# Grouped 5x5 convolutions as a polyphase filter on 16 TensorE tiles of 32x32

**Trace summary.** How to read it: one execution, slowest core, us unless ns; L and a number is a source line. 1 busy time by engine, 2 the same in 40 slices (tenths; PEclk the granted TensorE clock), 3 DMA queues, 4 the chain that set the end, 5 groups by cost and what they waited for, 6 DMA issues and landing times.

```text
span 609.2 us, 7664 instructions; the slowest of 8 cores (605.8 to 609.2 us)
## 1 busy us (share of the span) xinstructions
PE 571.9 (94%) x3044; PEld 332.9 (55%) x3044; DVE 445.4 (73%) x573; ACT 210.6 (35%) x356; POOL 20.5 (3%) x15
## 2 busy tenths in 40 slices
PE   0799999999999999999999759999999999999997
PEld 0344676666666667875544423454545555555563
DVE  4442677677667767663324949999999999999966
ACT  0310565665555565662204201421322222221000
POOL 0200000520000001000000000000000000000000
PEclk9999999999999999999999879999999999999999
DMA  8930200000000000000002850867067907680003
GB/s 235 281 139 2 103 1 2 34 1 1 1 0 2 1 1 1 0 1 2 0 1 47 201 125 1 186 146 196 15 141 153 220 0 157 137 185 2 1 0 138
DMA packets 14627, 43.56 MB, mean 72 GB/s; under 512 B 4608, under 2 KB 5376, under 8 KB 14208
## 3 DMA queue, kind: packets, MB, share of 16 engines
q1 hardware_dynamic: 13440, 40.98, 27.5%
q10 hardware_dynamic: 1152, 2.10, 0.9%
HBM read 14.42 MB, written 2.10 MB: 27 GB/s over the span
## 4 chain that ended last, share of the span: by engine, by line
PE 71%; DVE 17%; SPq 6%; DMA 3%; issue 2%; ACT 1%; POOL 0%; ACTq 0%; DVEq 0%
PE bank L480 10%; PE bank L501 10%; PE scores L617 9%; PE bank L490 8%; PE bank L529 8%; PE bank L591 7%; DVE side L956 6%; SPq L430 5%; DVE acc L956 5%; PE bank L518 5%; PE bank L471 5%; PE scores L633 4%; PE scores L650 2%; DMA u<-in_x 2%; PE bank L549 1%
## 5 line engine op out<-in xcount | busy, mean ns | idle before, releaser
L891 DVE TENSOR_REDUCE neg_max<-scores 128x1 f32<-128x1024 f32 x64 | 78.2, 1224 | 41.7 <-PE scores L617 40.1
L956 DVE SCALAR_TENSOR_TENSOR acc<-pad,dw_kv_sb,acc 128x1024 f32<-128x1024 f32 x80 | 102.1, 1277 | 6.3 <-ACT acc L659 6.3
L956 DVE SCALAR_TENSOR_TENSOR side<-pad,dw_kv_sb,side 128x1024 f32<-128x1024 f32 x72 | 91.9, 1276 | 0.0
L529 PE MATMUL bank<-x,w_sb 128*128 128x512 f32 x192 | 85.4, 595 | 2.2 <-ACT k_t L659 1.5
L659 ACT ACTIVATE probs<-scores,neg_max 128x1024 f32<-128x1024 f32 x64 | 71.4, 1116 | 38.6 <-DVE neg_max L891 36.8
L617 PE MATMUL scores<-k_st,q_st 128*128 128x512 f32 x256 | 80.1, 435 | 0.6 <-ACT probs L659 0.6
L490 PE MATMUL bank<-ident,probs 128*128 128x128 f32 x512 | 66.3, 272 | 0.5 <-DVE k_st L876 0.5
L490 PEld LDWEIGHTS bank<-ident,probs 128*128 128x128 f32 x512 | 59.3, 141 | 7.6 <-DVE k_st L876 0.7
L480 PE MATMUL bank<-u,wqk_sb 128*128 128x512 f32 x128 | 59.9, 616 | 3.3 <-ACT u L659 3.3
L501 PE MATMUL bank<-pt,vy 128*64 128x256 f32 x512 | 58.8, 382 | 0.6 <-DVE pt L896 0.6
L529 PEld LDWEIGHTS bank<-x,w_sb 128*128 128x128 f32 x192 | 35.4, 190 | 43.7 <-issue 41.6
(11 more groups left out here) (80 smaller groups left out, 502.3 us busy)
## 6 DMA issues: line engine op xcount, KB each, us to landing
kv_shifted<-pad SPq DMA_DIRECT2D x112, 144.0 KB, 3.3
shifted<-qpad SPq DMA_DIRECT2D x64, 153.0 KB, 3.4
w_sb<-in_w SPq DMA_DIRECT2D x4, 768.0 KB, 7.8
u<-in_x SPq DMA_DIRECT2D x4, 512.0 KB, 7.5
wqk_sb<-in_w0qk SPq DMA_DIRECT2D x4, 512.0 KB, 8.2
x<-in_x SPq DMA_DIRECT2D x1, 2048.0 KB, 12.7
wproj_sb<-in_wproj SPq DMA_DIRECT2D x1, 2048.0 KB, 18.5
out<-y ACTq DMA_DIRECT2D x8, 256.0 KB, 2.1
```

The costliest lines, as they stand in the source:

```text
L529: last = mm(b[:], w1_sb[:, k, t, :], x1[:, k, h * HALF:(h + 1) * HALF], start=(k == 0), stop=(k == CB - 1))
L891: v.tensor_reduce(neg_max[:, n % 4:n % 4 + 1], scores[n % 2][:], AX_X, ALU.max, negate=True)\
L956: v.scalar_tensor_tensor(dst, pads[d % 2][:, ty:ty + H, tx:tx + W], dw_kv_sb[:, d, taps[i]:taps[i] + 1], so_far, ALU.mult, ALU.add).then_i ...
```

**Starting point.**

| | before |
|---|---|
| time, median of 3 runs | 610.57 us (610.08 to 610.86) |
| the profiled execution: span on the slowest core | 609.2 us |
| TensorE busy | 571.9 us (94%) |
| TensorE weight loads | 332.9 us (55%) |
| VectorE busy | 445.4 us (73%) |
| ScalarE busy | 210.6 us (35%) |
| GpSimd busy | 20.5 us (3%) |
| TensorE's part of the chain that ended last | 71% |
| granted clock of the 8 cores | 0.988 to 0.997 |

**Task.**

```python
# x: (8, 512, 32, 32)
def _L1_conv_ref(x, w_qkv, w_dw, w_pw, w_proj):
    DIM, EPS, GROUPS_PW = 8, 1e-15, 192
    qkv = _conv(x, w_qkv)                                   # 1x1, 512 -> 1536 channels
    agg = _conv(_conv(qkv, w_dw, groups=w_dw.shape[0], pad=2),   # 5x5, each channel by itself
                w_pw, groups=GROUPS_PW)                     # 1x1 in groups of 8 channels
    qkv = jnp.concatenate([qkv, agg], axis=1)
    qkv = qkv.reshape(B, -1, 3 * DIM, H * W)                # 64 + 64 heads of 8 + 8 + 8 channels
    q = jax.nn.relu(qkv[:, :, :DIM])
    k = jax.nn.relu(qkv[:, :, DIM:2 * DIM])
    v = qkv[:, :, 2 * DIM:]
    v = jnp.pad(v, ((0, 0), (0, 0), (0, 1), (0, 0)), constant_values=1.0)
    vk = jnp.einsum('bhdn,bhen->bhde', v, k)
    out = jnp.einsum('bhde,bhen->bhdn', vk, q)
    out = out[:, :, :-1] / (out[:, :, -1:] + EPS)
    return x + _conv(out.reshape(B, -1, H, W), w_proj)      # 1x1, 1024 -> 512
```

**Patch.** A block of 128 channels, or "image", is now split into four phases (even and odd rows and columns) of 16x16 points with a border. A tile of the PE array takes 8 channels by 4 phases as its 32 rows and gives 8 outputs by 4 phases in its 32 columns; the 5x5 filter, with the pointwise weights in it, becomes 3x3 steps on the phases. So 16 tiles of 32x32 work on 16 groups of 8 channels, 256 columns each. This is done for q of all sets and for k, v of sets 2 and 4 (numbered 1 and 3 in the code), eight images. Their phases go out to device memory and come back with partitions rearranged (IMW, IMR); GpSimd multiplies the weights together during layer 0, and they take the same way (fused, WC). The result of q is rearranged through device memory again (QB); that of k, v is transposed by TensorE (TC). CONVQ, KVC and all their shifted copies are gone. For k, v of sets 1 and 3 ScalarE does two taps (TAPS) and VectorE 23. The attentions follow the order of `CHAIN`, and the rounds of the projection are changed to match.

```diff
-KV_MOVES = [0, 1, 1, 1, 1, 1, 1, 2]
-SCALAR_TAPS = [taps[:1 if moves else 2] for taps, moves in zip(OTHER_TAPS, KV_MOVES)]
-VECTOR_TAPS = [taps[1 if moves else 2:] for taps, moves in zip(OTHER_TAPS, KV_MOVES)]
-SHIFTS = [(0, 0), (0, 1), (2, 0), (3, 0)]
-MOVES = [(0, 0), (0, 1), (0, 3), (1, 0), (1, 2), (1, 4), (2, 1), (2, 3)]
-ROUNDS = [[0], [SETS], [1, SETS + 1], [2, SETS + 2], [3], [SETS + 3]]
+IMAGES = [(0, 0), (1, 1), (1, 0), (1, 2), (2, 0), (3, 1), (3, 0), (3, 2)]
+PHASES = 4
+HB, WB = H // 2, W // 2
+BLOCKS = HB * WB
+HPB, WPB = HP // 2, HP // 2
+REACH = 3
+CONV_BLOCKS = [(j, t) for j in range(SETS) for t in (1, 2) if (j, t) not in IMAGES]
+SCALAR_TAPS = list(range(2))
+VECTOR_TAPS = list(range(2, TAP_STEPS))
+CHAIN = [(0, 0), (0, 1), (1, 1), (1, 0), (0, 2), (0, 3), (1, 3), (1, 2)]
+ROUNDS = [[0], [1, SETS + 1], [SETS], [2, 3], [SETS + 3], [SETS + 2]]
...
+    for n, (j, t) in enumerate(IMAGES):
+        read = ("TC",) + IMAGES[n - 2] + (1,) if n >= 2 and IMAGES[n - 2][1] else None
+        add(10 * j + 1, ("PC", n), 4.3, ("IM", n), ("PC_READ", n - 1) if n else None, read)
...
-                    shift(kv_shifted, pads[d % 2], H, KV_SHIFTS, kv_shifted_in)
-                    shift(shifted, qpad, ROWS_Q, SHIFTS, shifted_in)
+                elif step[0] == "IMW":
+                    n = step[1]
+                    for which, count in copies(*[("P1",) + IMAGES[n] + (h,) for h in range(2)]):
+                        sp.wait_ge(emptied[which], count)
+                    sp.dma_start(image[n], img[n % 2].rearrange("p f a b -> p (f a b)")).then_inc(image_out[n % 2], 16)
+                elif step[0] == "IMR":
+                    n = step[1]
+                    sp.wait_ge(image_out[n % 2], 16 * (n // 2 + 1))
+                    if n >= 2:
+                        sp.wait_ge(pc_done, n - 1)
+                    rows = image[n].rearrange("(c r d) (f i) -> (r d f) c i", r=QUADS, d=DIM, f=PHASES)
+                    sp.dma_start(im[n % 2].rearrange("p c a b -> p c (a b)"), rows).then_inc(im_in[n % 2], 16)
+                elif step[0] == "WC":
...
+                    rows = fused[OF_IMAGES.index(IMAGES[n])].rearrange("(c r d) f m -> (r d f) c m", r=QUADS, d=DIM)
+                    sp.dma_start(wc[n % 2][:].rearrange("p c s a m -> p c (s a m)"), rows).then_inc(wc_in[n % 2], 16)
+                elif step[0] == "QB":
                     j = step[1]
+                    sp.wait_ge(pc_read, QIMAGES[j] + 1)
+                    for c in range(QUADS):
+                        rows = slice(c * QUAD, (c + 1) * QUAD)
+                        sp.dma_start(mixed[j, rows].rearrange("(r o) f b -> (o f) r b", r=QUADS),
+                                     mix[QIMAGES[j] % 2][rows]).then_inc(mixed_out, 16)
+                    sp.wait_ge(mixed_out, 16 * QUADS * (j + 1))
+                    sp.dma_start(q_agg[j], mixed[j].rearrange("p f b -> p (f b)")).then_inc(q_agg_in[j], 16)
...
+                elif kind == "TC":
+                    _, j, t, h = step
+                    n = IMAGES.index((j, t))
+                    pe.wait_ge(pc_read, n + 1)
+                    for i in range(4):
+                        by_channel = b[:].rearrange("p (c r m) -> p c r m", c=QUADS, r=QUADS)
+                        last = transpose(by_channel[:, :, i, :], mix[n % 2][:, i, h * P:(h + 1) * P], ident[:])
...
+                elif step[0] == "PC":
+                    n = step[1]
+                    pe.wait_ge(im_in[n % 2], 16 * (n // 2 + 1))
+                    pe.wait_ge(wc_in[n % 2], 16 * (n // 2 + 1))
+                    if n:
+                        pe.wait_ge(pc_read, n)
+                    for m in range(REACH * REACH):
+                        sx, dy = divmod(m, REACH)
                         for c in range(QUADS):
+                            for r in range(QUADS):
+                                rows = slice(r * QUAD, (r + 1) * QUAD)
+                                at = r % 2 * HALF
+                                last = mm(scores[r // 2][c * QUAD:(c + 1) * QUAD, at:at + BLOCKS],
+                                          wc[n % 2][rows, c, sx, dy, :], im[n % 2][rows, c, dy:dy + HB, sx:sx + WB],
+                                          start=(m == 0), stop=(m == REACH * REACH - 1))
+                    last.then_inc(pc_done, 1)
...
+                    if (j, t) in IMAGES:
...
+                        split = ps[:].rearrange("p (a y b x) -> p y x a b", y=2, x=2, b=WB)
+                        for y in range(2):
+                            fn(img[n % 2][:, 2 * y:2 * y + 2, rows2, PAD // 2:PAD // 2 + WB], split[:, y], ACT.Copy)
...
+                elif kind == "PC":
...
+                    for i in range(2):
+                        last = fn(mix[n % 2][:, 2 * i:2 * i + 2, :],
+                                  scores[i][:].rearrange("p (r b) -> p r b", b=HALF)[:, :, 0:BLOCKS],
+                                  ACT.Copy if t == 2 else ACT.Relu)
+                    last.then_inc(pc_read, 1)
```

More of the change, by code:

```diff
@@ new lines @@
+PHASES = 4
+HB, WB = H // 2, W // 2
+BLOCKS = HB * WB
+HPB, WPB = HP // 2, HP // 2
+PIX = HPB * WPB
+REACH = 3
+GROUP_ROWS = DIM * PHASES
+QIMAGES = [n for n, (j, t) in enumerate(IMAGES) if t == 0]
+CONV_BLOCKS = [(j, t) for j in range(SETS) for t in (1, 2) if (j, t) not in IMAGES]
+SCALAR_TAPS = list(range(2))
+VECTOR_TAPS = list(range(2, TAP_STEPS))
+CONV_STEPS = len(VECTOR_TAPS) + 1
+CHAIN = [(0, 0), (0, 1), (1, 1), (1, 0), (0, 2), (0, 3), (1, 3), (1, 2)]
+SHIFTS = [(0, 0)] * QUADS
+MOVES = [divmod(i, TAPS) for i in range(TAP_STEPS)]
@@ L149, in add, with conv, used @@
         needs[step], times[step] = [n for n in need if n], time
-    def conv(d):
-        return ("CONV", d, len(VECTOR_TAPS[d])) if d >= 0 else None
+    def conv(e):
+        return ("CONV", e, len(VECTOR_TAPS)) if e >= 0 else None
     whole = 4 * PASS * CB
-    chain = [(s, j) for j in range(SETS) for s in range(2)]
+    aggregated = {}
+    for j in range(SETS):
+        aggregated[j] = []
+        for t in (1, 2):
+            kind = "TC" if (j, t) in IMAGES else "PW"
+            aggregated[j] += [(kind, j, t, h) for h in range(2)]
+    place = {c: n for n, c in enumerate(CHAIN)}
+    def used(kind, s, j):
+        n = place[s, j]
+        earlier = [c for c in CHAIN[:n] if c[0] == s]
+        if not earlier:
+            return []
+        return [("VK",) + earlier[-1]] if kind == "VK" else [("NUM",) + earlier[-1] + (g,) for g in range(3)]
     for j in range(SETS):
@@ L159, in layer1 @@
         for h in range(2):
-            add(rank + 2, ("P1", j, 0, h), whole, loaded, *([("NUM", 0, j - 1, g) for g in range(3)] + [("CONVQ", j - 1, 1)] if j else []))
-            add(rank, ("P1", j, 1, h), whole, loaded, ("TV", j - 1, h) if j else None, conv(2 * j - 2))
-            add(rank + 2, ("P1", j, 2, h), whole, ("TK", j, h), ("P1", j, 0, 1), conv(2 * j - 1))
+            add(rank + 2, ("P1", j, 0, h), whole, loaded, *used("NUM", 0, j))
+            reused = [conv(CONV_BLOCKS.index((j, t)) - 2) if (j, t) in CONV_BLOCKS else None for t in (1, 2)]
@@ L165, in layer1 @@
+            add(rank, ("P1", j, 1, h), whole, loaded, ("TV", j - 1, h) if j else None, reused[0])
+            add(rank + 2, ("P1", j, 2, h), whole, ("TK", j, h), ("P1", j, 0, 1), reused[1])
         for h in range(2):
[L166 to L183, removed]
+            add(rank + 1, ("TK", j, h), PASS, ("P1", j, 1, h), *used("VK", 0, j))
@@ new lines, in layer1 @@
+            add(rank + 1, ("TV", j, h), PASS, ("P1", j, 2, h), *used("VK", 0, j))
+            for t in (1, 2):
+                if (j, t) in IMAGES:
+                    add(10 * place[1, j] - 2, ("TC", j, t, h), PASS, ("PC_READ", IMAGES.index((j, t))), *used("VK", 1, j))
+                else:
+                    e = CONV_BLOCKS.index((j, t))
+                    add(10 * place[1, j] - 2, ("PW", j, t, h), 4 * PASS, conv(e), *used("VK", 1, j))
+    for n, (j, t) in enumerate(IMAGES):
+        read = ("TC",) + IMAGES[n - 2] + (1,) if n >= 2 and IMAGES[n - 2][1] else None
+        add(10 * j + 1, ("PC", n), 4.3, ("IM", n), ("PC_READ", n - 1) if n else None, read)
@@ L184, in layer1 @@
+    for n, (s, j) in enumerate(CHAIN):
+        before = CHAIN[n - 1] if n else None
+        rank = 5 * n
+        made = [(k, j, h) for k in ("TK", "TV") for h in range(2)] if s == 0 else aggregated[j]
         add(rank, ("VK", s, j), 8 * PASS, *made, *([("NUM",) + before + (g,) for g in range(3)] if before else []))
-        q = [("P1", j, 0, h) for h in range(2)] if s == 0 else [("CONVQ", j, h) for h in range(2)]
+        q = [("P1", j, 0, h) for h in range(2)] if s == 0 else [("QA", j)]
         for g in range(3):
@@ L198, in layer1 @@
     done["P1", 0, 1, 1] = 1.0
-    to_copy = list(KV_BLOCKS)
+    to_read, to_tap = list(range(len(IMAGES))), list(range(len(CONV_BLOCKS)))
     ring = [0.0] * BANKS
     pe_free = dve_free = act_free = 0.0
```

(134 more changed lines are left out.)

238 lines of the change are left out of this document (103 added, 135 removed).

**Effect.** Run time went down by 5.0%.

| | before | after |
|---|---|---|
| time, median | 610.57 us | 580.66 us |
| ratio, 95% interval | | 0.9504 (0.949 to 0.9519) |
| span of the profiled execution | 609.2 us | 578.2 us |
| TensorE busy | 571.9 us | 542.7 us |
| VectorE busy | 445.4 us | 363.5 us |

The account below looks back on a forecast made before the run. The prediction took TensorE and VectorE to limit layer 1 together, and TensorE alone after the change. From 610.6 us it took 38 us less TensorE work and added 6 us of waits: 578 us, between 563 and 602.

Parts of the forecast that it names:

- Both engines together, not one: Layer 1, the last 245 us: TensorE and VectorE both almost full, so relieving either alone can't give much.
- The vector work removed: VectorE's convolution in layer 1: 167 steps become 96, at about 1.20 us each, so 85 us leave it.
- The tensor work removed: TensorE in layer 1: query convolution 58.2 us, k, v moves 14.8, half the pointwise work 7.2; 80 us removed.
- The cost of an image: New filter on TensorE: 9 steps an image at 0.45 us, eight images 33 us, 38 allowed.
- the allowance of 5 us for four times as many instructions: New filter on TensorE: 38 us allowed for eight images instead of 33, for issuing more instructions.
- New waits of 6 us: TensorE in layer 1: fewer fillers and two device-memory trips for each query image add 6 us of waiting.
- the 8.2 us for shifted copies: TensorE's wait for shifted copies in the kernel before, 8.2 us; image transfers were to take its place.
- TensorE alone sets the end: Layer 1: with 85 us off VectorE, it stops being a limit and TensorE alone sets the end.
- The way to the other side: New filter: tiles of different rows don't overlap, images cost 130 us, time about 670 us; chance of slower 0.14.

**Why the prediction was right, and where it was not.**

The change made the kernel 5% faster, 580.66 us after 610.57 us, and 578 us had been predicted, in a range of 563 to 602 us. **The main cause** is that layer 1 was held by three things at once, TensorE, VectorE and the shifted copies, and the change eased all three: with TensorE and VectorE both cut about as far as the change cuts them, in an unchanged order, the old kernel took 600.0 us; with three quarters of most shifted copies gone as well it took 577.4 us, within 4 us of the changed kernel. Neither engine's relief does it alone. Where only TensorE was relieved, VectorE's part of the chain that ended last rose from 17% to 30% of the span; in the changed kernel it is 5%, and SyncE's issuing of transfers, 6% before, is 0%. Fewer copies with both engines at full work, or with only one of them relieved, were not tried, so how much the copies are worth there is open.

- **Both engines together, not one.** Right. The prediction held that neither alone can give much. With VectorE's convolution cut from 167 to 96 steps and nothing else, 83 us less work, the time fell by 0.9 us. With TensorE's query convolution cut to 3 of 8 moves alone, 28 us less, it fell by 2.1 us. Both together gave 11.0 us.
- **The vector work removed.** Right: about 85 us forecast, 81.9 us less in the profile (445.4 to 363.5 us).
- **The tensor work removed.** Right: 80 us forecast for the query convolution, the k, v moves and half of the pointwise work. In the two traces they come to 58.2, 17.0 and 7.6 us, 83 us in all.
- **The cost of an image.** Wrong, and the step that failed most. The sum put 16 tiles of 32x32 side by side at the pace of four tiles of 128x32, 0.45 us for a step of 16 matmuls of 256 columns, and 38 us for eight images. They cost 50.5 us of busy time, 0.70 us a step, and 9.0 us of gaps inside them: 59.5 us. The mis-sized term is the allowance of 5 us for four times as many instructions: it was 59.5 - 33 = 26.5 us. Most of what an image costs is not its columns. With half the columns in every one of these matmuls the images still took 56.0 us where they had taken 58.9 us on the same core: busy time fell from 50.3 to 35.5 us, and the gaps grew from 8.6 to 20.5 us; on the other three cores of that die 4 to 5 us were saved. So an image is held by the supply of its 576 instructions, more than by its columns. The Trainium skill, "TensorE: Matmul & The Clock Gate", "Measured speedup vs the span model", gives a speedup of 10.6 for 16 tiles, 66% of 16; as an estimate from that page, 0.45 us a step would become 0.68 us. The trace agrees in busy time, with 0.70 us, and has 0.83 us with the gaps.
- **Instruction supply as the cause of the gaps.** Shown by the packet times of the traces; the prediction had 5 us for issuing more instructions and nothing for fetching them. On the eight cores of the changed kernel TensorE stood still 65 times inside images. All these gaps lie whole multiples of 256 TensorE instructions apart, and each ends 1.1 to 1.6 us after a packet of 16 KB on the queue named "instruction" has landed. No two such packets start less than 3.2 us apart, and a burst inside an image uses 256 instructions in 2.6 us. That queue moved 0.61 MB in 37 packets against 0.39 MB in 24 packets before; matmul and load records each rose from 3044 to 4676, 3264 more in all. The Trainium skill, "Runtime: NRT & Kernel Launch", "Instruction fetch mechanics", says that instructions are refilled in blocks of 16 KiB, 256 of them, and that a block's boundary is mostly hidden. By that the 3264 would be 12.75 blocks, and the trace agrees with 13 packets more; it doesn't agree on the hiding, with 9.0 us of gaps. What delays a packet is open: no run slowed or sped up the fetch by itself.
- **New waits of 6 us.** Wrong in the sign. The prediction held that the trips through device memory would leave TensorE waiting more, and that image transfers would take the place of the 8.2 us for shifted copies. TensorE's idle time in the layer fell from 17.6 to 15.4 us, although 9.0 us of it are the new gaps inside images: no image was waited for. An image leaves and comes back in one transfer each, landing after 3.0 and 4.3 us, where 16 copies were issued at 0.6 us each.
- **Why the sum came out near all the same.** By luck: two errors cancelled. TensorE's busy time fell by 28.9 us instead of 38, 9 us too little, and its idle time fell by 2.2 us instead of rising by 6, 8 us the other way.
- **"TensorE alone sets the end".** Too simple. TensorE is busy for 232.8 of the last 248.2 us, but the order in which it works decides whether it can be. The same changed kernel with the old order of attentions and rounds took 592.8 us, 12 us more, 6 us of it busy time and 7 us idle time of TensorE, which stood waiting for VectorE's first convolution and then between the steps of its attention, at a lower granted clock (0.89 instead of 0.96 from 375 to 420 us). The prediction gave the order no term.
- **The way to the other side.** It priced images at 130 us if tiles of different rows didn't overlap, 670 us in all. They did overlap, at 50.5 us.

The order is the part that surprised most in the trials. When the same cuts of work were made and the kernel's planner was left to lay out the steps anew, the kernel with less vector work took 624.5 us and the one with less tensor work 633.6 us, both slower than with all the work in place. The step from the old kernel with both cuts, 600.0 us, to the changed kernel, 580.7 us, is likely part order and part copies. They aren't independent, so no share of the 30 us is assigned to each: what is measured is 22.6 us for the copies in the old kernel with both engines cut, and 12 us for the order in the new one.

**What to carry to other kernels.**

Where two engines are both over 90% busy in a stage, look for a third limit that only shows when they are relieved; here it was the shifted copies, 16 transfers of 144 KB for a block, issued at 0.6 us each. When pricing many small matmuls, count instructions as well as columns: at 256 columns 16 tiles ran at 0.70 us a step and not 0.45 us, and halving the columns saved only 3 to 5 us of 59. When a planner makes the order of steps, hold the order fixed in an experiment that removes work, or the order is what is measured.

**What the runs showed of the hardware that was not expected.**

Small-tile matmuls make TensorE outrun its supply of instructions. A burst and the rest of the third image on core 0 of the changed kernel:

```profile
383.27 5.37 PE L701 MATMUL scores<-im,wc 32*32 32x256 f32 x267
...
392.33 0.69 PE L701 MATMUL scores<-im,wc 32*32 32x256 f32 x21 [3.69 <-issue]
```

The burst went at 20 ns for a matmul and its weight load, or 10 ns an instruction, and then TensorE stood still for 3.7 us without a wait that the views show. In the packet times of the trace, 16 KB of instructions came in this gap, from 390.0 to 391.0 us, 7.1 us after the packet before them had started, and TensorE went on 1.3 us after they had landed. Among the eight images this longest gap came while w_sb and the image of the next block were on their way (DMA share 0.49), and one of the shortest, 0.2 us, where the DMA engines were all but idle (share 0.01). That the transfers delay the fetch would fit this, but the last image had a share of 0.55 and a gap of only 0.7 us, and it wasn't tried by itself.

The clock took back part of what a cut saved. With 3 of 8 moves of the query convolution in the old order, five eighths of 58.2 us, or 36 us, were left out, and TensorE's busy time fell by 28 us. Its granted clock (1.00 is 2.4 GHz; a value between 0.5 and 1.00 is a mean of the levels of 1.2 and 2.4 GHz) was 0.77 in two stretches of 15 us in which it waited 6.7 and 6.2 us for copies and was busy for 10 us, and 0.73 in one in which it waited 10.6 us and was busy for 5 us. In the kernel before, the same stretches had 1.00, 1.00 and 0.95, with TensorE busy for 15.0, 14.1 and 8.5 us.
